# The last expert batch finished token chunk by token chunk, and condition weights spread later in VectorE's order

### What does this kernel compute?

```python
# condition: w = weights[subjects]; out = einsum('bct,bcd->bdt', x, w) + bias
for i in range(4):                               # experts; N = 4096 tokens, capacity 1024
    sel_p, sel_idx = jax.lax.top_k(score, capacity)
    p = jnp.where(jnp.isfinite(sel_p), sel_p, 0.0)[:, None]
    tok = flat_x[sel_idx]                        # (1024, 512)
    h = gelu(tok @ W1[i])                        # (1024, 2048)
    y = h @ W2[i] * p                            # (1024, 512)
    out = out.at[sel_idx].add(y)
```

### What does the change do?

In the weight preparation, the selection mask and all eight condition copies stand behind step 2's low parts in VectorE's order; before, the mask and four copies stood behind step 1's and four behind step 2's.

In the last batch, the last four inner chunks get slots of their own (w2h, w2l, hid, hh, hl have four slots in place of two). TensorE forms the four hidden chunks, the last three without other work between them, and then goes through the four banks, spending all four inner chunks on one bank before it turns to the next. ScalarE multiplies each bank by the gate when it is complete, and GpSimd issues each scatter-add when its bank is gated. The other seven batches are as before.

```diff
@@ -250,14 +250,13 @@
                     dve.wait_ge(m_hi, h + 1)
                     nc.vector.tensor_tensor(W["Ml"][:, h, :], bank_m[j][:, :], W["Mh"][:, h, :].bitcast(F32),
                                             ALU.subtract).then_inc(m_lo, 1)
-                if i == 1:
+                if i == 2:
 
                     dve.wait_ge(small_in, SMALL)
                     nc.vector.tensor_scalar(K["sel"][:, :], K["subj"][:, :], K.parts["part"][0:NSUB, :], None,
                                             ALU.is_equal).then_inc(zeroed, 1)
                     dve.wait_ge(zeroed, 2)
-                if i in (1, 2):
-                    spread_weights(nc, K, dve, 0, range((i - 1) * GB // 2, i * GB // 2))
+                    spread_weights(nc, K, dve, 0, range(GB))
             dve.wait_ge(sum_mm, 1)
             nc.vector.tensor_copy(K["colsum"][:, :], bank_t["k"][:, 0:4].rearrange("p (i two) -> p i two", two=2)[:, :, 0])
 
...
+        HELD = 4
...
         w1h, w1l = sb("w1h", [P, 2, TC, P], F32R), sb("w1l", [P, 2, TC, P], F32R)
-        w2h, w2l = sb("w2h", [P, 2, T], F32R), sb("w2l", [P, 2, T], F32R)
-        hid = sb("hid", [P, 2, BT])
-        hh, hl = sb("hh", [P, 2, BT], F32R), sb("hl", [P, 2, BT], F32R)
+        w2h, w2l = sb("w2h", [P, HELD, T], F32R), sb("w2l", [P, HELD, T], F32R)
+        hid = sb("hid", [P, HELD, BT])
+        hh, hl = sb("hh", [P, HELD, BT], F32R), sb("hl", [P, HELD, BT], F32R)
         y_sb = sb("y_sb", [P, CH, T])
         wait_here = sb("wait_there", [1, 3])
         no_rows = sb("no_rows", [1, NE])
...
@@ -1785,7 +1787,16 @@
                     one(n + 1, 1, (b + 1, 1, 1), (b + 1, 1, 0))
                     scatter(b, (2, 3))
                 else:
-                    scatter(b, range(CH))
+                    w1_low(END - 2, 0, b, PAIRS - 1, 0)
+                    w2_low(END - 3, 1, b, PAIRS - 2, 1)
+                    w1_low(END - 1, 1, b, PAIRS - 1, 1)
+                    w2_low(END - 2, 2, b, PAIRS - 1, 0)
+                    w2_low(END - 1, 3, b, PAIRS - 1, 1)
+                    pool.wait_ge(S["index_out"], NB)
+                    for c in range(CH):
+                        pool.wait_ge(S["y_ev"], b * CH + c + 1)
+                        pool.indirect_dma_start(out_rows, bass.IndirectOffsetOnAxis(ap=tok_out[:, c:c + 1], axis=0),
+                                                y_sb[:, c, :], None, compute_op=ALU.add).then_inc(S["scattered"], 16)
                     pool.wait_ge(S["scattered"], NB * CH * 16 + 16)
...
-            def gelu(n, k):
+            def gelu(n, k, slot):
                 act.wait_ge(S["h_mm"], n + 1)
-                nc.scalar.activation(hid[:, k, :], bank_h[k][:, :], ACT.Gelu).then_inc(S["h_act"], 1)
+                nc.scalar.activation(hid[:, slot, :], bank_h[k][:, :], ACT.Gelu).then_inc(S["h_act"], 1)
...
+            def held(b):
+
+                gelu(END - 4, 0, 0)
+                w1_high(END - 2, 0, b, PAIRS - 1, 0)
+                act.wait_ge(S["y_mm"], END - 4 + Y0)
+                w2_high(END - 3, 1, b, PAIRS - 2, 1)
+                gelu(END - 3, 1, 1)
+                w1_high(END - 1, 1, b, PAIRS - 1, 1)
+                w2_high(END - 2, 2, b, PAIRS - 1, 0)
+                gelu(END - 2, 0, 2)
+                w2_high(END - 1, 3, b, PAIRS - 1, 1)
+                gelu(END - 1, 1, 3)
+                out_free(act, b)
+                for c in range(CH):
+                    act.wait_ge(S["y_mm"], END - HELD + Y0 + c + 1)
+                    nc.scalar.activation(y_sb[:, c, :], bank_y[c][:, :], ACT.Copy,
+                                         scale=R["gate"][:, bass.ds(b * CH + c, 1)]).then_inc(S["y_ev"], 1)
+
...
         def _(dve):
             def one(n, k, w1=None, w2=None):
                 dve.wait_ge(S["h_act"], n + 1)
-                dve.wait_ge(S["y_mm"], n + Y0 - 1)
+                if k < 2:
+                    dve.wait_ge(S["y_mm"], n + Y0 - 1)
...
+                if not more:
+                    for k in range(HELD):
+                        one(END - HELD + k, k)
+                    return
...
+            def held(b):
+
+                hidden(END - 4, 0, b)
+                spend(END - 5, 1)
+                for k in range(1, HELD):
+                    hidden(END - HELD + k, k % 2, b)
+                for c in range(CH):
+                    cols = slice(c * P, (c + 1) * P)
+                    for k in range(HELD):
+                        if c == 0:
+                            pe.wait_ge(S["h_lo"], END - HELD + k + 1)
+                            pe.wait_ge(S["w2_lo"], END - HELD + k + 1)
+                        last = split_product(nc, bank_y[c][:, :], [((hh[:, k, cols], hl[:, k, cols]),
+                                                                    (w2h[:, k, :], w2l[:, k, :]))],
+                                             start=False, stop=k == HELD - 1)
+                    last.then_inc(S["y_mm"], 1)
...
-                with pe.Fori(0, LOOP) as i:
+                with pe.Fori(0, LOOP if more else LOOP - 1) as i:
...
+                if not more:
+                    held(b)
+                    return
...
```

More of the change, by code:

```diff
@@ L1676, in experts @@
         Y0 = 2
+        END = NB * HC
         def over_batches(eng, first, body):
@@ L1695, in rounds @@
             after_two()
-            with eng.Fori(1, LOOP) as i:
+            with eng.Fori(1, LOOP if more else LOOP - 1) as i:
                 two(i)
-            last = b * HC + HC
-            one(last - 2, 0, (b + 1, 0, 0) if more else None, (b, PAIRS - 1, 1))
-            one(last - 1, 1, (b + 1, 0, 1) if more else None, (b + 1, 0, 0) if more else None)
+            if more:
+                last = b * HC + HC
+                one(last - 2, 0, (b + 1, 0, 0), (b, PAIRS - 1, 1))
+                one(last - 1, 1, (b + 1, 0, 1), (b + 1, 0, 0))
         def out_free(eng, b):
@@ L1801, in w2_high @@
                 nc.scalar.copy(w2h[:, k, :], w2_at(pair, chunk)).then_inc(S["w2_hi"], 1)
-            def gelu(n, k):
+            def gelu(n, k, slot):
                 act.wait_ge(S["h_mm"], n + 1)
-                nc.scalar.activation(hid[:, k, :], bank_h[k][:, :], ACT.Gelu).then_inc(S["h_act"], 1)
+                nc.scalar.activation(hid[:, slot, :], bank_h[k][:, :], ACT.Gelu).then_inc(S["h_act"], 1)
             def one(n, k, w1, w2, between=None):
-                gelu(n, k)
+                gelu(n, k, k)
                 if w1:
@@ L1836, in first @@
                 one(1, 1, (0, 1, 1), (0, 1, 0))
+            def held(b):
[14 more added lines that the diff above has]
+                                         scale=R["gate"][:, bass.ds(b * CH + c, 1)]).then_inc(S["y_ev"], 1)
             def body(b, more):
-                for i in range(LOOP):
+                for i in range(LOOP if more else LOOP - 1):
                     for k in range(2):
                         one(b * HC + 2 * i + 2 + k, k, (b, i + 2, k), (b, i + 1 + k, 1 - k))
+                if not more:
+                    held(b)
+                    return
                 last = b * HC + HC
[L1843 to L1851, removed]
+                x_high(b + 1)
+                one(last - 2, 0, (b + 1, 0, 0), (b, PAIRS - 1, 1))
+                one(last - 1, 1, (b + 1, 0, 1), (b + 1, 0, 0))
+                one(last, 0, (b + 1, 1, 0), (b + 1, 0, 1), between=lambda: gated(b))
+                one(last + 1, 1, (b + 1, 1, 1), (b + 1, 1, 0))
             over_batches(act, first, body)
@@ L1887, in body @@
                     index_in(b + 1)
-                with dve.Fori(0, LOOP) as i:
+                with dve.Fori(0, LOOP if more else LOOP - 1) as i:
                     for k in range(2):
@@ L1894, in body @@
                 nc.vector.tensor_copy(tok_out[:, :], R["token"][:, bass.ds(b * CH, CH)]).then_inc(S["index_out"], 1)
-                if more:
-                    x_low(b + 1)
+                if not more:
+                    for k in range(HELD):
+                        one(END - HELD + k, k)
+                    return
+                x_low(b + 1)
                 one(last - 2, 0)
                 one(last - 1, 1)
-                if more:
-                    one(last, 0)
+                one(last, 0)
                 gated(b)
-                if more:
-                    one(last + 1, 1)
+                one(last + 1, 1)
             over_batches(dve, first, body)
@@ L1950, in body @@
                 last = n + HC
-                if more:
-                    x_transposes(b + 1, 0)
-                    x_transposes(b + 1, 1)
-                hidden(last - 2, 0, b)
[L1955 to L1959, removed]
+                if not more:
+                    held(b)
+                    return
+                x_transposes(b + 1, 0)
+                x_transposes(b + 1, 1)
+                hidden(last - 2, 0, b)
+                x_free(b + 1, 2)
+                x_transposes(b + 1, 2)
+                x_free(b + 1, 3)
+                x_transposes(b + 1, 3)
```

(8 more changed lines are left out.)

### Where does the old version spend its time?

How to read it: one execution, slowest core, us unless ns; L and a number is a source line. 1 busy time by engine, 2 the same in 40 slices (tenths; PEclk the granted TensorE clock), 3 DMA queues, 4 the chain that set the end, 5 groups by cost and what they waited for, 6 DMA issues and landing times. The chain is left out here.

```text
span 1953.5 us, 26867 instructions
## 1 busy us (share of the span) xinstructions
PE 1851.0 (95%) x9384; PEld 1429.0 (73%) x9384; DVE 943.3 (48%) x1589; ACT 627.5 (32%) x1088; POOL 716.1 (37%) x525
## 2 busy tenths in 40 slices
PE   6799999999999999999999997999999999999996
PEld 4576776767677677776777776888888888888884
DVE  4566656656665565656432575233424242333321
ACT  4333333333333333323323212333333333333331
POOL 1232212323231232223100014556656574757563
PEclk9999999999999999999999998999999999999998
DMA  7000101001010100102023114214303330422011
GB/s 254 22 1 17 49 5 59 0 23 42 13 52 5 46 13 16 48 5 70 6 91 112 66 61 153 78 34 137 65 21 86 107 64 0 129 86 43 2 19 22
DMA packets 68533, 103.83 MB, mean 53 GB/s; under 512 B 12305, under 2 KB 29457, under 8 KB 68497
## 3 DMA queue, kind: packets, MB, share of 16 engines
q1 hardware_dynamic: 53568, 76.92, 12.0%
q0 software_dynamic: 7200, 16.78, 4.8%
q10 hardware_dynamic: 7728, 9.65, 1.4%
HBM read 78.16 MB, written 25.17 MB: 53 GB/s over the span
## 5 line engine op out<-in xcount | busy, mean ns | idle before, releaser
L1860 DVE CAST hh<-hid 128x512 fp32r<-128x512 f32 x128 | 92.3, 721 | 453.8 <-ACT hid L1805 453.8
L1730 POOL TENSOR_TENSOR w1l<-w_raw,w1h 128x512 fp32r<-128x512 f32 x112 | 185.1, 1653 | 153.6 <-ACT w1h L1797 153.5
L441 POOL TENSOR_TENSOR prob<-prob,rinv 128x512 f32<-128x512 f32 x64 | 66.8, 1043 | 465.3 <-DVE rinv L702 465.3
L95 PE MATMUL bank_o<-Mh,mix_h 128*128 128x512 f32 x512 | 212.4, 415 | 2.3 <-DVE mix_l L673 1.4
L95 PE MATMUL e_h<-xh,w1h 128*128 (+1 forms) x512 | 203.7, 398 | 5.6 <-POOL w1l L1730 5.6
L97 PE MATMUL bank_o<-Mh,mix_l 128*128 128x512 f32 x512 | 203.2, 397 | 0.0
L96 PE MATMUL bank_o<-Ml,mix_h 128*128 128x512 f32 x512 | 202.9, 396 | 0.0
L96 PE MATMUL e_h<-xl,w1h 128*128 (+1 forms) x512 | 202.8, 396 | 0.0
L97 PE MATMUL e_h<-xh,w1l 128*128 (+1 forms) x512 | 202.7, 396 | 0.0
L95 PE MATMUL e_y<-w2h,hh 128*128 128x512 f32 x512 | 201.2, 393 | 0.0
L96 PE MATMUL e_y<-w2l,hh 128*128 128x512 f32 x512 | 200.7, 392 | 0.0
(11 more groups left out here) (303 smaller groups left out, 3555.6 us busy)
## 6 DMA issues: line engine op xcount, KB each, us to landing
w_raw<-in_W_dram SPq DMA_DIRECT2D x56, 512.0 KB, 4.4
stage<-in_x_dram SPq DMA_DIRECT2D x8, 1024.0 KB, 6.0
x_res<-in_x_dram SPq DMA_DIRECT2D x32, 256.0 KB, 2.7
out_dram<-x_res SPq DMA_DIRECT2D x32, 256.0 KB, 2.0
flat_dram<-flat_sb ACTq DMA_DIRECT2D x32, 256.0 KB, 2.0
rows<-out_dram SPq DMA_DIRECT2D x4, 1024.0 KB, 5.3
stage<-in_W_dram SPq DMA_DIRECT2D x8, 512.0 KB, 5.6
x_res<-out_dram SPq DMA_DIRECT2D x3, 1024.0 KB, 5.3
```

The source lines that it names most:

```text
L95: nc.tensor.matmul(out, ah, bh, start=start and n == 0, stop=False)
L441: nc.gpsimd.tensor_tensor(prob[:, i % 2, :, :], prob[:, i % 2, :, :], rinv[:, :].unsqueeze(2).to_broadcast([P, HB, C]), ALU.mult).then_inc ...
L1730: nc.gpsimd.tensor_tensor(w1l[:, k, :, :], w1_at(pair, chunk), w1h[:, k, :, :].bitcast(F32), ALU.subtract).then_inc(S["w1_lo"], 1)
L1860: nc.vector.tensor_copy(hh[:, k, :], hid[:, k, :]).then_inc(S["h_hi"], 1)
```

### What were the times without the change?

| | before |
|---|---|
| time, median of 3 runs | 1959.88 us |
| the profiled execution: span | 1953.5 us |
| TensorE matmul busy | 1851.0 us (95%) |
| VectorE, ScalarE, GpSimd busy | 943.3, 627.5, 716.1 us |
| mean granted TensorE clock, share of full speed | 0.981 |
| GpSimd w1l of one inner chunk (112 of them) | mean 1653 ns |
| DMA of the last 24 us: out_dram scatter-adds | 4, 256 KB each, median 5.4 us to landing |

### What was predicted before the run?

TensorE, busy for 95% of the span, was taken as the bound, so only its idle time and the end count. Sum: 1959.9 - 3.5 - 6 + 0.7 = 1951.1 us; predicted 1951.0 us, range 1947.0 to 1954.5.

### What happened to the run time?

About level: a run takes 0.31% less time than it did.

The changed kernel took 1949.17 us (median of 18 runs, 1945.55 to 1952.96); the kernel before, in the runs beside it, 1956.03 us. The ratio is 0.9969, with a 95% interval of 0.996 to 0.9978: 6.1 us less (4.3 to 7.8). The ratio is taken over all runs, so it is not quite that of the two medians, which lie 6.9 us apart. The profiled execution spans 1945.2 us, its own time is 1947.4 us.

A forecast was written before the change was run, and what follows sets the result against it.

The forecast's parts named there:

- The end of the kernel, forecast at -6 us: After the last product: three scatter-add issues of 1.86 us hide under products, the last starting about 2 us after, not 8.
- The landing: End of the kernel: the time after the last scatter-add issue, in which its data lands, was claimed to be unchanged.
- Stalls in the last batch, forecast at +0.7 us: Last batch: w1l of the last inner chunk and hl of the last slot have less product time to hide under.
- The case that was feared most: Last batch: VectorE's cast, 2.97 us beside GpSimd, stalls TensorE about 3 us per held chunk, three chunks; time about 1960 us.
- The moved condition copies, forecast at -3.5 us: Weight preparation: with the copies behind Ml, Al and Ml come at about 32 us, ending TensorE's 3.46 us idle wait.
- the part of WZ that was feared to land late: Weight preparation: the last part of WZ lands between 33 and 36.7 us, which may take 1 us back.
- eight copies (about 2 us) fall into slack: Weight preparation: the eight condition copies, moved behind Ml, take about 2 us of time in which nothing waits for them.

### Why the total was close, though one of its two gains never came

**Main cause of the measured gain.** The last three of four scatter-add issues, 1.86 us each, no longer follow the last product. With banks finished one after another, three are issued while TensorE still works, and the last starts 1.39 us after the last product's start instead of 8.25. With all four issues held back until every bank was gated, and nothing else altered, the kernel was 5.5 us slower than the whole change (roughly 3 to 8) and level with the kernel before (ratio 0.9997). With the new last batch alone it was 6.9 us faster than before, as good as the whole change within the interval.

**The end of the kernel, forecast at -6 us: right in mechanism, a little small.** The last issue came 6.86 us earlier after the last product. The landing, which was forecast as unchanged, gave 0.6 us more: from the last issue's start to the end it was 10.9 us before and 10.3 us after. Where the four issues were held back it was 11.4 us, with the median transfer landing after 5.4 us instead of 5.0. In all six traces, scatter-adds that were packed closely landed a little later (medians of 5.2 to 5.4 us against 4.8 to 5.0).

**Stalls in the last batch, forecast at +0.7 us: right, with 0.5 us measured.** The stretch from the second batch to the last product's start grew by 0.51 us. The low part of the last first-layer weight chunk, which GpSimd forms, kept TensorE's weight load waiting for 0.7 us. The case that was feared most, VectorE's cast held up for 2.97 us at each held chunk, did not come: one cast took 1.02 us in place of 0.43 beside GpSimd, and TensorE's waits for VectorE in this stretch were 0.2 us in all.

**The moved condition copies, forecast at -3.5 us: wrong.** The forecast was that eight copies of condition weights, put behind the low parts of the third head group, would let TensorE go on 3.5 us earlier and cost nothing there. Right was what they mostly waited for in the kernel before: of the first four copies, 6.38 us in all, one took 4.447 us beside a GpSimd subtraction of 4.51 us and one 1.46 us, to the end of the subtraction before it, while a copy alone takes 0.19 us. Right was also that TensorE would be freed: its next products started 3.6 us earlier (34.05 us against 37.66), and the part of WZ that was feared to land late held nothing up, as the products that read it followed without idle time. The Trainium skill (SBUF — State Buffer, Who interferes with whom) says that a VectorE copy in a two-port mode and a GpSimd instruction exclude each other for the whole instruction; by that rule, the trace agrees.

The step that failed was "eight copies (about 2 us) fall into slack". That price was read from the second four copies before, 0.84 us for all. Ahead of each copy VectorE reads the number of a subject into a register, and the copy takes the weights that this number names (the lookup). The four had been issued behind four subtractions that VectorE worked off without a gap (2.47 us for the four), so that the lookup of each subject was done before VectorE came to the copy. In their new place, right behind a wait for the mask, VectorE had nothing left to work on: it sat idle ahead of each copy, for 0.56 us or more ahead of seven of the eight, all eight took 7.04 us instead of 2, and the low parts of the last head group came out at 45.8 us, no earlier than before. With the lookups replaced by fixed rows, the eight took 1.73 us at the same place, the attention's first latent product came 6.4 us earlier and the kernel was 6.3 us faster than the whole change (four runs, roughly 2 to 10 us). That open lookups cost what was missed is shown. That hidden lookups made the early price is an inference, but the traces bear it out: copies start 0.75 us apart whether the one ahead takes 0.19 or 0.45 us, so a lookup goes on beside it; and of the first four copies before, only the first had idle time ahead of it, 1.10 us, while the others came up behind copies that were held for 1.46 and 4.447 us. That 1.10 us stood in a row that the forecast was made from, and it was the sign to price. The Trainium skill (TensorE: Matmul & The Clock Gate, Architectural detail) gives VectorE a queue of eight instructions in strict order. If lookups run ahead of what waits in such a queue, they are hidden while VectorE is busy and not while it is idle; the 0.84 us behind a backlog and the 7.04 us without one agree with that, and no run here shows the depth.

**What the same wait cost beyond that.** TensorE finished its early products sooner and had nothing to do until VectorE's last operation of the weight preparation, the column sums, so its idle time ahead of its next product was 7.08 us, where it had been 1.57 us before. The granted clock was 0.50 of full speed from 44 to 52 us, the lower of its two levels (1.2 and 2.4 GHz), against 0.79 before, and 0.63 from 48 to 58 us, against 0.83. The first latent product came 1.67 us later than in the kernel before; some 30 us on, at the first of the attention's score products, 1.25 us of that were left (87.78 against 86.53 us). In the kernel with only the copies moved it came 0.9 us later, at a clock of 0.79, and the runs of that kernel gave +1.0 us (-1.2 to +3.1): the promised gain is excluded, a small loss is likely and not proven.

**Sum.** By the traces: +1.67 at the start, +0.51 - 6.86 - 0.6 at the end, -5.3 us; by the runs -6.1 us (-7.8 to -4.3). Forecast were -8.8 us from a start of 1959.9. The predicted 1951 us stood near the measured 1949.17 because the kernel before took 1956.03 us in the runs beside it, not 1959.9: the time agreed better than the reasoning did.

### What carries over to other kernels?

At the end of a kernel, look at how the last outputs become complete: if all accumulators finish together, their stores or scatters queue up behind the last product, and reordering the last products so that one accumulator finishes at a time hides all but one. Before moving a group of small operations whose addresses come from values read on the device, price it by the gaps between them when the engine has nothing queued ahead, not by their duration where they follow a backlog; here that was 0.75 us a piece against 0.2. And where one engine's wait is removed, check which other wait stood just behind it: TensorE was freed 3.6 us earlier and then waited 5.5 us longer.

### What did the runs show of the hardware that was not expected?

- A value read into a register of VectorE just ahead of the copy that uses it costs about 0.56 us in the open (0.75 us from one copy to the next, in all three kernels that had the eight in a row; 1.20 us ahead of the last of them), only 0.30 us where the copy ahead took 0.45 us, and nothing visible behind a backlog of 2.47 us.
- An idle stretch of 7 us on TensorE was followed by 32 small products at a median of 421 ns instead of 280, at a granted clock of 0.63 instead of 0.83; the same idle stretch in the kernel with only the copies moved was followed by a clock of 0.79 and a median of 310 ns.
- Four scatter-adds of 256 KB landed after a median of 5.2 to 5.4 us when they were issued 1.86 us apart (three kernels), and after 4.8 to 5.0 us when they were 2.2 to 2.7 us apart (three kernels).
- The same unchanged stretch of 1.14 ms took 1137.3 to 1142.5 us in single executions of five kernels, and 1146.3 us in the one with fixed rows, which is more than the whole effect under study. Differences of 0.3% here need stage marks or many runs, not two spans.
